# Moving the key projections, the statistics and the finishing pieces to other steps of a cross-attention period

**Trace summary.** How to read it: one execution, slowest core, us unless ns; L and a number is a source line. 1 busy time by engine, 2 the same in 40 slices (tenths; PEclk the granted TensorE clock), 3 DMA queues, 4 the chain that set the end, 5 groups by cost and what they waited for, 6 DMA issues and landing times. The chain is left out here.

```text
span 6626.7 us, 179348 instructions
## 1 busy us (share of the span) xinstructions
PE 4553.9 (69%) x65296; PEld 2841.1 (43%) x65296; DVE 3889.8 (59%) x7508; ACT 3072.4 (46%) x6506; POOL 1932.3 (29%) x2295
## 2 busy tenths in 40 slices
PE   3554887878754463778878875466677487777786
PEld 2332544545522231445545542255454254444453
DVE  2554777777722463777877862322223477777784
ACT  1211666666722120466666662233212266666674
POOL 1103323233200202555554510000000554544550
PEclk6555999999966555899999986677777599999998
DMA  1201433434200211333334410133200233333331
GB/s 26 39 17 46 102 84 83 103 83 95 66 4 1 39 25 25 87 83 83 83 84 90 91 38 4 32 98 98 72 0 0 67 86 78 86 79 82 84 83 28
DMA packets 417698, 406.61 MB, mean 61 GB/s; under 512 B 164532, under 2 KB 334388, under 8 KB 416664
## 3 DMA queue, kind: packets, MB, share of 16 engines
q1 hardware_dynamic: 416920, 395.97, 26.9%
HBM read 131.28 MB, written 2.25 MB: 20 GB/s over the span
## 5 line engine op out<-in xcount | busy, mean ns | idle before, releaser
L1226 DVE TRANSPOSE_TENSOR_REDUCE cross_block_max<-cross_psum 128x25 f32<-128x800 f32 x2304 | 2276.0, 1003 | 889.4 <-PE cross_psum L1039 841.4
L1173 ACT ACTIVATE cross_prob<-cross_psum 128x400 f32<-128x400 f32 x4608 | 2065.5, 501 | 848.9 <-PE cross_psum L1083 805.9
L1095 PE MATMUL cross_psum<-cross_prob,cross_v_and_ones 128*32 128x200 f32 x18432 | 1087.0, 355 | 87.7 <-ACT cross_prob L1173 38.3
L1039 PE MATMUL cross_psum<-cross_q_packed,cross_k_packed 64*128 64x100 bf16 x18432 | 855.8, 213 | 274.7 <-DVE cross_block_max L1226 145.0
L1083 PE MATMUL cross_psum<-cross_q_packed,cross_k_packed 64*128 64x100 bf16 x18432 | 836.0, 210 | 260.7 <-ACT cross_prob L1173 201.8
L1039 PEld LDWEIGHTS cross_psum<-cross_q_packed,cross_k_packed 64*128 64x128 bf16 x18432 | 508.5, 97 | 893.0 <-DVE cross_block_max L1226 442.3
L1083 PEld LDWEIGHTS cross_psum<-cross_q_packed,cross_k_packed 64*128 64x128 bf16 x18432 | 542.5, 97 | 398.5 <-ACT cross_prob L1173 335.7
L1095 PEld LDWEIGHTS cross_psum<-cross_prob,cross_v_and_ones 128*32 128x32 f32 x18432 | 501.7, 113 | 305.8 <-ACT cross_prob L1173 52.1
L985 POOL CAST cross_k_part<-cross_k_rest 128x512 bf16<-128x512 f32 x288 | 176.8, 614 | 1417.6 <-ACT cross_k_rest L1148 1417.6
L1062 PE MATMUL cross_psum<-cross_ctx_channels,cross_w 128*128 128x512 f32 x576 | 351.3, 694 | 115.8 <-DMA cross_ctx_channels<-in_ctx_t 49.3
L1070 PE MATMUL cross_psum<-cross_w,cross_ctx_channels 128*128 128x128 f32 x2304 | 352.0, 298 | 32.4 <-ACT cross_v_and_ones L1152 26.4
(11 more groups left out here) (208 smaller groups left out, 5650.4 us busy)
## 6 DMA issues: line engine op xcount, KB each, us to landing
cross_k_packed<-cross_k_part SPq DMA_DIRECT2D x576, 384.0 KB
cross_ctx_tokens<-in_ctx_n SPq DMA_DIRECT2D x64, 704.0 KB, 4.6
attend_ctx_channels<-in_ctx_t SPq DMA_DIRECT2D x32, 722.0 KB
cross_ctx_channels<-in_ctx_t SPq DMA_DIRECT2D x32, 704.0 KB, 6.0
attend_ctx_tokens<-in_ctx_n SPq DMA_DIRECT2D x32, 665.5 KB
cross_q_packed<-cross_q_part SPq DMA_DIRECT2D x576, 25.0 KB
self_q_packed<-self_q_part SPq DMA_DIRECT2D x192, 50.0 KB
self_k_packed<-self_k_part SPq DMA_DIRECT2D x192, 50.0 KB
```

What stands on the lines that cost most here:

```text
L1039: mm = pe.matmul(flat[:, o:o + TOK], kx[rn][rows, pr, k0:k0 + P], qx[rn][rows, pr, :], start=True, stop=True, tile_position=(a * SLOT, 0))
L1095: mm = pe.matmul(ps[32 * j:32 * j + 32, SUM, half_ * 2 * TOK:(half_ + 1) * 2 * TOK], v[rv][:, c0:c0 + 32], prob[:, k % PROBS, :, j * TOK:( ...
L1173: act.activation(prob[:, k % PROBS, a, :], ps[:, bank_of("S", u, a, r), 0:GT], ACT.Exp, scale=ISQ).then_inc(prob_ready, 1)
L1226: dve.tensor_reduce(bmax[:, u, :], flat[:, base:base + 2 * GT].rearrange("p (k i) -> p k i", i=32), AX.X, ALU.max, apply_transpose=True).t ...
```

**Old kernel.**

| | before |
|---|---|
| time, median of 3 (lowest to highest) | 6646.0 us (6638.23 to 6648.06) |
| profiled execution: time, span | 6628.52 us, 6626.7 us |
| busy over the span: PE, DVE, ACT, POOL | 69%, 59%, 46%, 29% |
| 1300 to 1500 us (first cross-attention): PE, DVE, ACT busy of 200 us | 159.85, 150.07, 131.05 |
| 3000 to 3300 us (second): PE, DVE, ACT busy of 300 us | 242.72, 235.52, 197.10 |
| 5700 to 6000 us (third): PE, DVE, ACT busy of 300 us | 230.91, 226.20, 192.19 |
| key projection L1062, whole run | x576, 351.3 us |
| value projection L1070, whole run | x2304, 352.0 us |
| idle of VectorE before L1226, put down to PE L1039 | 841.4 us |
| idle of ScalarE before L1173, put down to PE L1083 | 805.9 us |

**Reference program.**

```python
# x: (32, 100, 128), context: (32, 1444, 128)
kv = norm(context) @ W_kv + b_kv              # norm: none in the first of the three
k, v = split(kv)
scores = einsum('bqhd,bkhd->bhqk', q, k) / sqrt(8)
attn = softmax(scores, axis=-1)
out = einsum('bhqk,bkhd->bqhd', attn, v)
x = x + out @ W_o + b_o
```

**Patch.** The key projections of a sample go from steps 21, 22, 23 to steps 0, 1, 2 of the period after. The transposes go from 18, 19, 20 to 21, 22, 23. The value projections go from 11, 12, 13 to 9, 11, 13. The twelve statistics go from two in each of steps 2 to 7 to two in each of steps 5 to 8 and four in step 10, and their twelve aggregations from four in each of 8 to 10 to six in each of 12 and 13. The five finishing pieces go from one in each of steps 10 to 14 to steps 9 (two of them), 11, 14 and 15. The rest of the diff makes indices and waits follow.

```diff
-            T_AT = (18, 19, 20) if normed else ()
-            K_AT = (21, 22, 23)
-            V_AT = (11, 12, 13)
-            FINISH_AT = range(LATE + 2, LATE + 7)
-            STATS_AT, AGGR_AT = 2, 8
+            T_AT = (21, 22, 23) if normed else ()
+            K_AT = (0, 1, 2)
+            V_AT = (9, 11, 13)
+            FINISH = {9: (0, 1), 11: (2,), 14: (3,), 15: (4,)}
+            STATS = {5: range(0, 2), 6: range(2, 4), 7: range(4, 6), 8: range(6, 8), 10: range(8, 12)}
+            AGGR = {12: range(0, 6), 13: range(6, 12)}
...
                             def project_k(u, t):
                                 bank_empty("K", u, t, b)
                                 if normed:
-                                    pe.wait_ge(xt_ready, at(t3 * 3 + t + 1))
+                                    pe.wait_ge(xt_ready, at(p * 3 + t + 1))
...
-                                if soon and u in K_AT:
+                                if prep and u in K_AT:
                                     project_k(u, K_AT.index(u))
...
                             def keys(u, t):
                                 if t == 0:
-                                    act.wait_ge(kparts_ready, at(t3 * NKPART))
-                                act.wait_ge(k_ps, at(t3 * 3 + t + 1))
+                                    act.wait_ge(kparts_ready, at(p * NKPART))
+                                act.wait_ge(k_ps, at(p * 3 + t + 1))
...
-                                if prev and u in FINISH_AT:
-                                    part = FINISH_AT.index(u)
+                                for part in FINISH.get(u, ()) if prev else ():
```

More of the change, by code:

```diff
@@ L863, in exists @@
                         return 0 <= (b if u >= LATE else b - 1) < NB
-                    return 0 <= b < NB if kind == "turn" else -2 <= b < NB - 2 if kind == "V" else -3 <= b < NB - 3
+                    return 0 <= b < NB if kind == "turn" else -3 <= b < NB - 3 if kind == "T" else -2 <= b < NB - 2
                 def run(body):
@@ L1020, in bank_empty @@
                             elif kind == "K":
-                                pe.wait_ge(k_ready, at((b + 3) * 3 + k + 1))
+                                pe.wait_ge(k_ready, at((b + 2) * 3 + k + 1))
                             else:
@@ L1025, in period @@
                         def period(b, r, prev, now, nxt, prep, soon, load):
-                            n, t3 = b + 1, b + 3
+                            n, p, t3 = b + 1, b + 2, b + 3
                             rn = (r + 1) % 3
@@ L1058, in project_k @@
                                 if normed:
-                                    pe.wait_ge(xt_ready, at(t3 * 3 + t + 1))
+                                    pe.wait_ge(xt_ready, at(p * 3 + t + 1))
                                 elif t == 0:
-                                    pe.wait_ge(ctx_in, loads_before + (t3 + 1) * NCTX)
+                                    pe.wait_ge(ctx_in, loads_before + (p + 1) * NCTX)
                                 pe.matmul(ps[:, bank_of("K", u, t, r), :], W[:, 0:P], xt[:, t * TBLK:(t + 1) * TBLK],
@@ L1195, in statistics @@
                         def statistics(t, u):
-                            if STATS_AT <= u < STATS_AT + 6:
-                                if u == STATS_AT:
+                            for c in STATS.get(u, ()):
+                                if c == 0:
                                     dve.wait_ge(ctx_in, loads_before + (t + 1) * NCTX)
[L1199 to L1202, removed]
+                                dve.bn_stats(stats[:, c, :], xn[:, c, :]).then_inc(stats_done, 1)
+                            for c in AGGR.get(u, ()):
+                                if c == 0:
                                     dve.wait_ge(xn_ready, at(t * 3))
@@ L1205, in statistics @@
                                     dve.sem_inc(passed, 1)
-                                for c in range(4 * (u - AGGR_AT), 4 * (u - AGGR_AT) + 4):
-                                    dve.bn_aggr(mv[:, c, :], stats[:, c, :]).then_inc(stats_done, 1)
-                            if u == AGGR_AT + 3:
+                                dve.bn_aggr(mv[:, c, :], stats[:, c, :]).then_inc(stats_done, 1)
+                            if u == max(AGGR):
                                 dve.wait_ge(stats_done, at((t + 1) * 2 * CHUNKS))
```

**After the run.** New time over old: 1.0251, so slower.

| | before | after |
|---|---|---|
| median time | 6645.36 us | 6810.59 us |
| ratio (95% interval) | | 1.0251 (1.0233 to 1.0269) |
| profiled execution: span | 6626.7 us | 6810.2 us |
| idle of VectorE before its maxima, put down to TensorE | 841.4 us | 1019.3 us |
| idle of ScalarE before the exponentials, put down to TensorE | 805.9 us | 892.9 us |

A forecast was written before the change was run, and what follows sets the result against it. No engine was taken as full: TensorE, VectorE and ScalarE move in step. 77 us (96 periods) plus 58 us (64 normed) made 135 us; less a quarter for stalls that only move, 100 us less: 6546 us, range 6470 to 6635 us.

The forecast's parts named there:

- 0.8 us a period as hidden: Key projections in steps 0 and 1, in TensorE's wait and beside VectorE's backlog: 77 us over 96 periods.
- the reading of the row: TensorE's 1.01 us wait before the transpose at 1226.52: row names ScalarE, read as a wait for VectorE.
- The second term: Normed stages, step 11: values' 1.10 us wait shrinks as the first finishing piece comes a step earlier; 0.6 us.
- The third term: Statistics partly beside projections, value projections in alternate steps letting both engines catch up: 0.3 us.
- the danger that was named: Step 9 finishing awaits delayed values, VectorE limits steps 9 to 13: 6710 us; slower by over 0.2%: chance 0.12.

The follow-up runs named there:

- VectorE's part alone: Kernel before with only statistics, aggregations and finishing pieces in their new steps; keys, transposes and value projections as before: 6634.05 us, 0.9975.

**Why the prediction was wrong.**

The main cause of the slowdown is a wait for a bank that the key projection in step 1 brought about: with it, the scores of that step need the bank of the turned maxima, and VectorE reads those only behind its own reduction of the step. The waits of TensorE's matmuls for that reading rose from 22.7 to 122.4 us, and letting VectorE read them first, with nothing else altered, took the changed kernel from 6810.59 to 6634.32 us (0.9989 of the kernel before, where the change had 1.0251).

Point by point:

- The prediction took 0.8 us a period as hidden by the key projections in steps 0 and 1, in all three cross-attentions. This step failed. The wait ahead of the transpose did shrink, from 1.01 to 0.31 us, and in that the reading of the row was right: it named ScalarE, but the transpose started at 1226.52 us, 0.14 us behind the end of VectorE's reduction of the block maxima. But the projection in step 1 was priced as 0.56 us of TensorE beside a backlog of VectorE. The shared ring of three banks was left out, although the diff shows that the projection takes a place in it. Moving the keys alone cost 141 us.
- The reductions' starts in the first cross-attention (medians over 26 periods) show what the place is worth without the wait. Start to start, steps 21 to 23 and then 0 to 2 took:

| | steps 21 to 23 | steps 0 to 2 | together |
|---|---|---|---|
| before | 6.65 us | 3.57 us | 10.22 us |
| after the change | 4.60 us | 7.22 us | 11.82 us |
| after, turned maxima read first | 4.59 us | 5.58 us | 10.17 us |

So even without the wait the keys' new place gains 0.05 us a period there, not 0.8. The place was not bad in itself: with two of the three projections one step later (steps 0, 2 and 3) the whole change took 6585.58 us, 54 us less than the kernel before.

- The second term, 0.6 us in each normed period from reading the sums a step earlier, had the right wait and left out where its time would go. In the kernel before, the matmuls of the value products waited 28.5 us in the second and 26.5 us in the third cross-attention for ScalarE or VectorE, 0.86 us a period; with VectorE's part alone moved, no such wait is left. Yet that kernel was only 12 us faster, where 38 us had been put on this term. In its third cross-attention (means over 26 periods) steps 10 to 14 took 2.65 us a period less, but step 9, with two finishing pieces, 1.29 us more, and steps 15 to 20 1.67 us more, where the transposes now waited for the normed context. What the term is worth with the transposes moved too was not measured by itself.
- The third term, 0.3 us from spreading statistics and value projections, had the wrong sign for the projections: placing them in steps 9, 11 and 13 alone made the kernel 88 us slower. In the first cross-attention, which grew by 42.4 us, TensorE's matmuls spent 24.4 us more in waits for which the profile names no engine and no semaphore ("issue").
- Of the danger that was named, one half, VectorE crowded in steps 9 to 13, did not come about: VectorE's part alone was 0.9975 of before. The other half was that the first finishing piece must wait for values which the projection in step 9 delays. VectorE waits ahead of that piece in 9 of 96 periods with the whole change, 141.8 us in all, and in 6 before, 128.6 us, so this is not what took the time. But value projections and VectorE's part together cost 36 us more than the two alone add up to, and why stays open.

The sizes, from kernel to kernel: with keys and transposes back, the rest of the change cost 112 us; putting them in their new place with the maxima read first took 117 us off again (6751.54 to 6634.32); the wait for the bank then added 174 to 176 us. These are steps of one path, so their sum, 169 to 171 us against a measured 165, says nothing of the causes. Most of the 117 us was gained in the normed stages, where the transposes move too: from first to last reduction the three cross-attentions took 1211, 1297 and 1331 us with keys and transposes back, and 1213, 1263 and 1275 us with them in the new place and the maxima read first. With the transposes back TensorE waited 19.3 and 18.0 us in the two normed stages for the normed context, and 1.2 us in all with them moved; the rest of the transposes' part was not tried alone.

Why the moved value projections lengthen the "issue" waits stays open; what these waits are, the trace shows in part. In the changed kernel one of 4.71 us, up to 1075.79 us, lies between the first and the second of eight matmuls of one block, where the program waits for nothing:

```profile
1070.87 0.21 PE L1042 MATMUL cross_psum<-cross_q_packed,cross_k_packed 64*128 64x100 bf16 x1
1075.79 0.49 PE L1042 MATMUL cross_psum<-cross_q_packed,cross_k_packed 64*128 64x100 bf16 x7 [4.71 <-issue]
```

The DMA engines are full meanwhile and TensorE does nothing (columns: the busy time of PE, PEld, DVE, ACT and POOL, the granted clock, DMA share, GB/s):

```profile
1068.00:1071.00 3.00, 3.00 (x61) 2.25 (x58) 2.88 (x4) 2.45 (x7) 0.38 (x1) 1.00 1.05 215
1071.00:1075.30 4.30, 0.08 (x1) 0.00 (x0) 0.48 (x1) 0.23 (x1) 0.00 (x0) 0.78 1.01 265
1075.80:1080.50 4.70, 4.26 (x71) 2.77 (x70) 3.33 (x5) 2.27 (x6) 0.00 (x0) 0.53 0.14 28
```

Instructions come over a DMA queue of their own: 519 packets with 8.50 MB. One of them runs within this gap, from 1073.18 to 1074.53 us (DMA queues between 1071.1 and 1075.8 us; packets, MB, share of 16 engines):

```profile
q1 hardware_dynamic: 822, 1.19, 97.4%
q8 instruction: 1, 0.02, 1.8%
```

The other gaps are like it. By the records of the packets, each of the 80 "issue" gaps of over 1.5 us in the changed kernel's cross-attentions ends 1 to 2 us behind the end of such a packet; with the same moments put 8 us earlier only 11 do. With the value projections alone moved it is 70 of 70, in the kernel before 52 of 53. The gaps also return at the same place in the program: it writes out six periods in its loop, and in the first cross-attention every sixth period has such a gap in TensorE's block for the maxima of step 14 (4.71, 4.71, 4.70 and 4.71 us). So TensorE runs out of instructions in these gaps, as far as such a coincidence can show it.

What makes the instructions late is not shown. That the packing fills the DMA engines fits the gap above, but in the third cross-attention of the kernel before the median DMA share within such gaps was 0.24, and no run took the packing away. With the value projections moved the first cross-attention has 25 of these gaps, as before, with 83.9 us in place of 57.0. The Trainium skill, page "Runtime: NRT & Kernel Launch", section "Instruction fetch mechanics", says that an engine fetches its instructions over a DMA queue in blocks of 16 KiB, and that crossing into the next block is mostly hidden. The packets' size, 8.50 MB in 519, agrees, and so do the 80 gaps against 519 packets.

**What to carry to other kernels.**

Before an extra goes into another step of a software pipeline, write out the order in which shared banks are handed round, in the new order, and look at who has to free the bank that each user gets: a short operation can pull another engine's reading into the critical step. Where a reading frees a bank for the engine ahead, let it go ahead of long work on its own engine; here a swap of two operations was worth 174 us. A row that names the last releaser has to be tested against the other engines' timelines, and "beside a backlog" is no hiding place until the buffers between the engines are counted.

**What was not expected of the hardware.**

Behind a gap TensorE's clock can be low: in the stretch of 4.7 us behind the 4.71 us gap, in which TensorE did nothing, the granted clock was 0.53, near the lower of its two levels (1.2 of 2.4 GHz), and eight matmuls of the scores took 0.52 to 0.59 us in place of 0.35. In the 7.9 us after that it was 1.00. So this gap cost more than its own length. It can happen behind the bank wait too: behind the 1.37 us wait shown above two parts of a key projection took 2.07 us at a granted clock of 0.56 (1093.5 to 1097.2 us), though behind the same wait a period earlier they took 1.12 us, so the wait alone does not decide it.
